# Attention scores on half of TensorE's rows for each head, with two padded query buffers for the row maxima

### Which function is being tuned?

```python
qkv = h @ W_qkv + b_qkv
q, k, v = qkv.reshape(b, l, 3, H, D)...          # H = 16, D = 18, l = 1024
scores = einsum('blhd,bmhd->bhlm', q * D ** -0.5, k)
attn = softmax(scores, axis=-1)
o = einsum('bhlm,bmhd->blhd', attn, v)
# layer 2 also normalises q and k over the 18 features of each head
```

### Which lines change?

The stacked query tile `qr` loses its slice for each head: two heads now share a slice, head 0 and 2 in partitions 0 to 54, heads 1 and 3 in partitions 64 to 118, with no zeros and no clearing. A score matmul takes only the 55 rows of its head (54 for the maxima of the third layer), in the lower or the upper half of the array. The maxima of the first two layers still take all 128 rows with a padded query tile, of which there are now two, used in turn by the parts; the order of the max tasks goes head by head within a block of queries and keys rather than block by block within a head.

```diff
@@ -652,6 +652,7 @@
     STAGE = 2 if few else 1
     STACKS = 4 if few else 2
     MROW = 3 * HD
+    rows_of = lambda h, n: slice(64 * (h % 2), 64 * (h % 2) + n)
     f = lambda ap: ap.bitcast(F32)
     with ExitStack() as ph:
         tag = f"a{l}_"
@@ -680,8 +681,8 @@
         ql = [sb(f"ql{i}", [P, queries], F32R) for i in range(STAGE)]
         kh = [sb(f"kh{i}", [P, SEQ], F32R) for i in range(2)]
         kl = [sb(f"kl{i}", [P, SEQ], F32R) for i in range(STAGE)]
-        qz = None if few else sb("qz", [P, 4, QW], F32R)
-        qr = [sb(f"qr{i}", [P, 4, queries], F32R) for i in range(STACKS)]
+        qz = [] if few else [sb(f"qz{i}", [P, 4, QW], F32R) for i in range(2)]
+        qr = [sb(f"qr{i}", [P, 2, queries], F32R) for i in range(STACKS)]
         kr = [sb(f"kr{i}", [P, 2, SEQ], F32R) for i in range(STACKS)]
         rows_v = slice(0, HP + 1)
         one = kr[1][rows_v, 0, 0:P] if norm else sb("one", [HP + 1, P], F32R)[:, :]
@@ -710,7 +711,7 @@
         qr_in = [sem(f"qr_in{i}") for i in range(STACKS)]
         kr_in = [sem(f"kr_in{i}") for i in range(STACKS)]
         m_in = [sem(f"m_in{i}") for i in range(STACKS * HALVES)]
-        z_in = [sem(f"z_in{h}") for h in range(4)]
+        z_in = [sem(f"z_in{i}") for i in range(2)]
         block = ph.enter_context(nc.Block())

         PIECES = (slice(0, QUADS * P), slice(QUADS * P, QK), slice(QK, NW))
@@ -718,6 +719,11 @@
         tile_of = lambda n, j: n * NT + j
         SMALL = 16 * (4 if norm else 3)

+        def max_tile(e):
+
+            pair, h = divmod(e, 4)
+            return (h if few else (0, 2, 1, 3)[h]), pair // CPB, pair % CPB
+
         def staged(n, j, high):

             kind, c, w = TILES_QK[j]
@@ -759,23 +765,23 @@
             if n >= STACKS:
                 eng.wait_ge(sc, 2 * TPB * HALVES * (n - STACKS + 1))
             else:
-                eng.wait_ge(ones_ok, 2 * (n + 1))
-
-        def stack_rows(eng, n, stacks, per_head, blocks, done):
+                eng.wait_ge(ones_ok, n + 1)
+
+        def stack_rows(eng, n, stacks, blocks, done):

             for h in range(4):
                 for a, src in enumerate(blocks):
                     at = 64 * (h % 2) + HD * a
-                    eng.dma_start(f(stacks[n % STACKS][at:at + HD, h // (2 // per_head), :]), f(src[HP * h:HP * h + HD, :])).then_inc(
+                    eng.dma_start(f(stacks[n % STACKS][at:at + HD, h // 2, :]), f(src[HP * h:HP * h + HD, :])).then_inc(
                         done[n % STACKS], 16)

         def stack_queries(eng, n):
             hi, lo = qh[n % STAGE], ql[n % STAGE]
-            stack_rows(eng, n, qr, 2, (hi, lo, hi), qr_in)
+            stack_rows(eng, n, qr, (hi, lo, hi), qr_in)

         def stack_keys(eng, n):
             hi, lo = kh[n % 2], kl[n % STAGE]
-            stack_rows(eng, n, kr, 1, (hi, hi, lo), kr_in)
+            stack_rows(eng, n, kr, (hi, hi, lo), kr_in)

         def low_weights(eng, done, i, before=0):

@@ -801,20 +807,20 @@
                 n, half = divmod(g, HALVES)
                 for h in range(4):
                     row = 64 * (h % 2) + MROW
-                    sp.dma_start(f(qr[n % STACKS][row:row + 1, h, half * QW:(half + 1) * QW]).rearrange("o (t c) -> o t c", c=P),
+                    sp.dma_start(f(qr[n % STACKS][row:row + 1, h // 2, half * QW:(half + 1) * QW]).rearrange("o (t c) -> o t c", c=P),
                                  f(mh[h * TPW:(h + 1) * TPW, :])).then_inc(m_in[g % (STACKS * HALVES)], 16)

             def alone(g):

                 n, half = divmod(g, HALVES)
-                if g == 0:
-                    sp.wait_ge(zeros_ok, 1)
+                if g < 2:
+                    sp.wait_ge(zeros_ok, g + 1)
+                else:
+                    after(sp, "max", g - 2, NMX - 1)
                 wait_high(sp, n, half)
                 for h in range(4):
-                    if g:
-                        after(sp, "max", g - 1, (h + 1) * CPB * TPW - 1)
                     head = slice(HP * h, HP * h + HD)
-                    sp.dma_start(f(qz[head, h, :]), f(qh[0][head, half * QW:(half + 1) * QW])).then_inc(z_in[h], 16)
+                    sp.dma_start(f(qz[g % 2][head, h, :]), f(qh[0][head, half * QW:(half + 1) * QW])).then_inc(z_in[g % 2], 16)

             def rows(n):
                 stack_free(sp, n)
@@ -852,13 +858,12 @@

         @block.gpsimd
         def _(pool):
-            if not few:
-                pool.memset(f(qz[:, :, :]), 0.0).then_inc(zeros_ok, 1)
+            for z in qz:
+                pool.memset(f(z[:, :, :]), 0.0).then_inc(zeros_ok, 1)
             low_weights(pool, w_lo, 0)
             low_weights(pool, w_lo, 1, 3)
             for n in range(QUADS):
                 for i in (range(STACKS) if n == 0 else ()) if norm else range(n, min(n + 1, STACKS)):
-                    pool.memset(f(qr[i][:, :, :]), 0.0).then_inc(ones_ok, 1)
                     pool.memset(f(kr[i][:, :, :]), 1.0).then_inc(ones_ok, 1)
                 for j, (kind, c, w) in enumerate(TILES_QK):
                     i = tile_of(n, j)
@@ -906,8 +911,7 @@
                 kind, c, w = TILES_QK[j]
                 if kind == "q" and n >= STAGE:
                     if not few:
-                        for h in range(4):
-                            act.wait_ge(z_in[h], 16 * ((n - 1) * HALVES + c + 1))
+                        act.wait_ge(z_in[c], 64 * n)
                     wait_stacked(act, n - STAGE)
                 elif n >= 2:
                     wait_stacked(act, n - 2)
@@ -1026,7 +1030,8 @@
                 elif kind == "max":
                     if e == 0 and n:
                         dve.wait_ge(comb, n)
-                    r = dve.tensor_reduce(mx[:, e // CPB, e % CPB:e % CPB + 1], ps, AX, ALU.max)
+                    h, t, c = max_tile(e)
+                    r = dve.tensor_reduce(mx[:, h * TPW + t, c:c + 1], ps, AX, ALU.max)
                 elif kind == "turn":
                     if n:
                         wait_maxima(dve, n - 1)
@@ -1046,7 +1051,7 @@
             def bias_rows():

                 if norm:
-                    dve.wait_ge(ones_ok, 4)
+                    dve.wait_ge(ones_ok, 2)
                 dve.memset(f(bv), 0.0).then_inc(one_ok, 1)
                 dve.wait_ge(one_ok, 1)
                 for row in (0, HP):
@@ -1141,18 +1146,18 @@
                     r = spread_heads(ps, rdev, TPC * e, TPC)
                 elif kind == "max":
                     unit, half = divmod(n, HALVES)
-                    h, t, c = e // (CPB * TPW), e // CPB % TPW, e % CPB
+                    h, t, c = max_tile(e)
                     tokens, keys = slice(half * QW + t * P, half * QW + (t + 1) * P), slice(c * CH, (c + 1) * CH)
                     if few:
                         if e == 0:
                             wait_stacked(pe, unit)
-                        r = pe.matmul(ps, qr[unit][:, h, tokens], kr[unit][:, h // 2, keys], start=True, stop=True)
+                        rows = rows_of(h, MROW)
+                        r = pe.matmul(ps, qr[unit][rows, h // 2, tokens], kr[unit][rows, h // 2, keys], start=True, stop=True)
                     else:
                         if e == 0:
                             wait_high(pe, unit, NT - 1)
-                        if t == 0 and c == 0:
-                            pe.wait_ge(z_in[h], 16 * (n + 1))
-                        r = pe.matmul(ps, qz[:, h, t * P:(t + 1) * P], kh[unit % 2][:, keys], start=True, stop=True)
+                            pe.wait_ge(z_in[n % 2], 64 * (n // 2 + 1))
+                        r = pe.matmul(ps, qz[n % 2][:, h, t * P:(t + 1) * P], kh[unit % 2][:, keys], start=True, stop=True)
                 elif kind == "turn":
                     pe.wait_ge(comb, n + 1)
                     r = pe.transpose(ps[0:4 * TPW, 0:P], top[:, :], k["ident"][:, :])
@@ -1177,8 +1182,9 @@
                 for h in (2 * pr, 2 * pr + 1):
                     if at == 0 and RING + h in plan.opened:
                         after(pe, *plan.bank_user[plan.opened[RING + h]])
-                    r = pe.matmul(psS[:, h, 0:QW], kr[n % STACKS][:, h // 2, kt * P:(kt + 1) * P],
-                                  qr[n % STACKS][:, h, half * QW:(half + 1) * QW], start=True, stop=True)
+                    rows = rows_of(h, MROW + 1)
+                    r = pe.matmul(psS[:, h, 0:QW], kr[n % STACKS][rows, h // 2, kt * P:(kt + 1) * P],
+                                  qr[n % STACKS][rows, h // 2, half * QW:(half + 1) * QW], start=True, stop=True)
                 r.then_inc(sc, 1)

             def weigh(at):
```

### What does the profiler show before the change?

One profiled execution on the slowest core, in us unless ns is written; L12 is line 12 of the kernel. 1 busy time (PEld: TensorE's weight loads), 2 busy tenths in 40 slices (PEclk: granted clock), 3 DMA queues, 4 the chain that ended last, 5 costly groups with the idle time before them and its releaser, 6 DMA issues. The chain is left out here.

```text
span 1538.1 us, 20284 instructions; the slowest of 8 cores (1516.7 to 1538.1 us)
## 1 busy us (share of the span) xinstructions
PE 1293.9 (84%) x7383; PEld 874.4 (57%) x7383; DVE 892.4 (58%) x2026; ACT 666.6 (43%) x1066; POOL 290.2 (19%) x246
## 2 busy tenths in 40 slices
PE   4778867899999977879899868999999956959895
PEld 1333436555555457778799755655555445956454
DVE  4777858576767253664633566565657345372624
ACT  2333315255556623222233343456565633344463
POOL 1001007000020022450500141101010021047313
PEclk9999968899999977877779888899999977989897
DMA  7212100111202033202000002020202031003120
GB/s 197 71 43 64 36 1 13 43 37 39 53 5 51 1 101 143 81 0 82 1 0 1 1 0 55 4 53 4 52 4 52 1 108 62 1 1 73 45 87 30
DMA packets 21434, 65.26 MB, mean 42 GB/s; under 512 B 6890, under 2 KB 10946, under 8 KB 19416
## 3 DMA queue, kind: packets, MB, share of 16 engines
q1 hardware_dynamic: 19032, 60.43, 13.8%
q0 software_dynamic: 2304, 3.54, 1.0%
HBM read 42.54 MB, written 0.33 MB: 28 GB/s over the span
## 5 line engine op out<-in xcount | busy, mean ns | idle before, releaser
L1029 DVE TENSOR_REDUCE a_stats<-a_psM 128x1 f32<-128x512 f32 x520 | 332.6, 684 | 131.2 <-PE a_psM L1155 114.4
L894 ACT ACTIVATE a_shared<-a_psS 128x1024 f32<-128x1024 f32 (+1 forms) x320 | 285.6, 937 | 209.6 <-PE a_psS L1180 208.9
L1180 PE MATMUL a_psS<-a_qr,a_kr 128*128 128x512 f32 (+1 forms) x640 | 191.7, 391 | 4.7 <-DMA a_qr<-a_mh 3.6
L1669 DVE TENSOR_TENSOR g_gl<-g_g,g_gh 128x512 fp32r<-128x512 f32 (+1 forms) x99 | 79.6, 805 | 197.8 <-ACT g_g L1637 197.6
L1155 PE MATMUL a_psM<-a_kh,a_qz 128*128 128x512 f32 x469 | 180.2, 429 | 8.2 <-ACT a_t L955 4.2
L1194 PE MATMUL a_psO<-a_shared,a_v 128*32 128x512 f32 (+1 forms) x1280 | 159.8, 572 | 1.0 <-ACT a_shared L894 1.0
L1155 PEld LDWEIGHTS a_psM<-a_kh,a_qz 128*128 128x128 f32 x469 | 82.7, 190 | 114.4 <-DVE a_stats L1029 85.5
L1180 PEld LDWEIGHTS a_psS<-a_qr,a_kr 128*128 128x128 f32 x640 | 115.2, 194 | 47.6 <-ACT a_shared L894 19.4
L1636 ACT ACTIVATE g_gh<-g_psU,f_b1e 128x512 fp32r<-128x512 f32 (+1 forms) x63 | 41.5, 659 | 127.8 <-PE g_psU L1698 127.7
L1713 PE MATMUL g_psA<-f_W2H,g_gh 128*128 128x288 f32 x234 | 73.1, 313 | 14.6 <-DVE g_gl L1669 7.7
L449 PE MATMUL r_psR<-r_A,r_sel 128*128 128x288 f32 (+42 forms) x128 | 43.9, 425 | 46.3 <-DVE r_A L355 39.0
(11 more groups left out here) (323 smaller groups left out, 2543.8 us busy)
## 6 DMA issues: line engine op xcount, KB each, us to landing
r_wc<-in_w_cond SPq DMA_DIRECT2D x8, 1306.1 KB
f_raw<-in_w SPq DMA_DIRECT2D x5, 1728.0 KB, 9.3
f_raw<-in_w SPq DMA_DIRECT2D x6, 1296.0 KB, 12.0
room<-in_wqkv SPq DMA_DIRECT2D x3, 2304.0 KB, 10.4
a_qr<-a_qh SPq DMA_DIRECT2D x64, 72.0 KB
a_kr<-a_kh SPq DMA_DIRECT2D x64, 72.0 KB
a_qz<-a_qh SPq DMA_DIRECT2D x64, 36.0 KB
a_qr<-a_ql SPq DMA_DIRECT2D x32, 72.0 KB
```

The costliest lines, as they stand in the source:

```text
L894: act.activation(probs[kt % 2][:, 2 * pr:2 * pr + 2, :], psS[:, 2 * pr:2 * pr + 2, 0:QW], ACT.Exp, scale=SCALE).then_inc(ex, 1)
L1029: r = dve.tensor_reduce(mx[:, e // CPB, e % CPB:e % CPB + 1], ps, AX, ALU.max)
L1180: r = pe.matmul(psS[:, h, 0:QW], kr[n % STACKS][:, h // 2, kt * P:(kt + 1) * P], qr[n % STACKS][:, h, half * QW:(half + 1) * QW], start=Tr ...
L1669: dve.tensor_tensor(gl[:, g % GS, :], g32[:, g % GS, :], gh[:, g % GS, :].bitcast(F32), ALU.subtract).then_inc(glow, 1)
```

### How long did it take before?

| what | value |
|---|---|
| median time of 3 executions | 1536.56 us |
| lowest time | 1535.56 us |
| span of the profiled execution, slowest core (core 7) | 1538.1 us |
| spans of the eight cores in that execution | 1516.7 to 1538.1 us |
| TensorE busy | 1293.9 us (84%) |
| VectorE busy | 892.4 us (58%) |
| ScalarE busy | 666.6 us (43%) |
| GpSimd busy | 290.2 us (19%) |
| max matmuls of layers 1 and 2, L1155 (469 records) | 180.2 us busy |
| reductions to maxima, L1029 (520) | 332.6 us busy |
| score matmuls, L1180 (640) | 191.7 us busy |
| weigh matmuls, L1194 (1280 records) | 159.8 us busy |

### Faster or slower?

Change in run time: +1.8%.

The changed kernel takes 1564.93 us (median), the kernel before 1535.87 us in the same rounds. Some of these executions ran in a slower state, with a lower granted clock on one die; the ratio of the others is 1.0178, with a 95% interval of 1.0149 to 1.0207: the change costs about 27 us.

What follows compares the result with a forecast made beforehand. TensorE was taken to bound the steady step of the first two layers. Pairing saves 59 us, tiling visits cost 51 us, leaving about 8 us; with 3 us from the third layer the forecast was 1526 us, range 1484 to 1568 us.

Steps and rivals of the forecast that it cites:

- The pace of the stretch: First two layers, 128 steps: TensorE sets the 3.04 us step; VectorE, needing 2.48 us for four maxima, follows.
- The saving: First two layers' score pairs: both heads stream at once, saving 0.46 us a step, 59 us over 128 steps.
- The cost of the tilings: First two layers: two new tiling visits a step, each 0.20 us for entering and leaving, cost 0.40 us, 51 us in all.
- The sum: First two layers: 59 us saved against 51 us for tiling visits leaves a gain of about 8 us.
- The third layer: Its 32 steps, with maxima sharing the new tiling, gain an estimated 0.1 us each, 3 us.
- The strongest way to slower: Score pairs: second head's weights load exposed, another 0.20 us, so pairs save nothing; 51 us uncompensated, near 1588 us; slower: 0.21.

### Why the prediction missed

The prediction put the changed kernel at 1526 us, a gain of 11 us; it became slower by about 27 us. That the 1565 us still lie inside the stated range of 1484 to 1568 us is owed to its width and not to the reasoning. The main cause is TensorE's change of tiling, that is, of the rows and columns of the array that a matmul uses. With the scores on half rows and the maxima on all rows, work of different tilings alternates within each step of the first two layers, and every stretch of one tiling starts about 0.20 us late: the steady step grew from 3.04 to 3.39 us. With only the scores, and the maxima of the third layer, put back on all rows the kernel took 1531 us instead of 1565, and its step 3.04 us; with the maxima of the first two layers moved to half rows as well, so that in a steady step nothing alternates but the weighing, it took 1511 us; with the same half-row matmuls merely grouped, 1520 us.

- **The pace of the stretch: right.** The prediction took TensorE as the limit of the steady step of 3.04 us, with VectorE close behind at 2.48 us for four maxima. With the maxima on half rows as well TensorE got faster, and the step stopped at 2.70 us with VectorE busy for 2.48 us of it.
- **The saving: right.** It expected a pair of heads to stream together, 0.46 us a step. In the trace a half-row pair shows as one record of 0.50 us, as long as a single matmul, and four grouped scores held TensorE for 0.66 us where four full-row scores, grouped in the kernel before, held it for 0.93 us (504.73 to 505.66). The 0.27 us between them are, within rounding, the two saved streams of 0.23 us less one change of tiling of 0.20 us.
- **The cost of the tilings: the mechanism was right, its size was half of what it is, and this is the step that failed.** The prediction read from a lone maximum between two 32-column operations (0.43 us instead of 0.23 us) that entering and leaving together cost 0.20 us, and charged 0.20 us for each of the two score pairs of a step, 0.40 us. But 0.20 us is what one stretch pays, and the work that comes back afterwards pays it again. In the trace after, the half-row pair holds TensorE for 0.44 us and the full-row maximum behind it for 0.43 us. Four stretches more a step make 0.80 us; less the 0.46 us saved, 0.34 us are left, and the measured step grew by 0.35 us (3.04 to 3.39 us). Taking two changes out again by grouping gave back 0.40 us a step.
- **The sum.** The prediction put 8 us of gain on the first two layers; their score loops grew by 15.6 and 17.8 us. That is less than 128 times 0.35 us (45 us), because only steps with four maxima among their scores pay in full. In layer 1 on core 0, a step that also holds a block of 32-column matmuls grew by 0.14 us (4.26 to 4.40 us), and the last eleven steps, with one maximum in all, went from 26.9 to 25.0 us. Part of the growth is clock: averaged over the loop, the granted clock fell from 1.00 to 0.99 in layer 1 and from 0.98 to 0.95 in layer 2 (medians of the cores), and in layer 2 on core 0 a step of 3.39 us took 4.37 us where the clock stood at 0.83 (1000 to 1010 us). If for each step the shortest of the eight cores is taken, before and after, the two layers grow by 28 us; by this estimate about 5 of the 33 us go with the clock.
- **The third layer: right in kind and near in size.** The prediction gave it 3 us; its loop fell by 4.5 us (61.5 to 57.0 us), its step from 1.71 to 1.48 us. There maxima and scores share the half-row tiling, so the same score matmuls are a gain, in spite of a lower clock at the start of that loop (below).
- **The strongest way to slower: right in direction, wrong in its mechanism.** It feared that the second head's weights load exposed behind the first's. The two half-row loads appear together in 0.19 us, as long as one load alone, while two full-row loads took 0.30 us. What was exposed was the first load of every stretch, on the way back as on the way in.

The Trainium skill, "TensorEngine Tiling (Array Packing)", section "Key Properties", states that changing the tiling mode, not just the tile, drains TensorE. The trace agrees: at each change the next weights start to load only with their matmul, after 0.25 us or more without a load, and the stretch starts 0.20 us late. The Trainium skill, "TensorE: Matmul & The Clock Gate", section "Part 3: Packing small matmuls — row/col tiling", states that small matmuls, each placed in its own tile of the array, run concurrently. The trace agrees here too (two heads in one record of 0.50 us), and with scores and maxima both on half rows the kernel took 1.7% less than the one before.

### What carries over to other kernels?

Moving matmuls to part of the array's rows pays by how many of them stand next to each other in that tiling, not by how many there are: count the stretches, charge about 0.2 us to each start, in both directions, and compare with the 0.23 us that a paired 512-column matmul saves (both at full clock, as measured here). If other work stands between them, either bring it into the same tiling or group the packed matmuls; both turned this loss of 1.8% into a gain, of 1.7% and 1.1%. When a price is read from a lone visit in a trace, ask whether the work that follows the visit pays as well.

### What did the runs show of the hardware?

Two half-row weight loads for different halves of the array overlapped: two in 0.19 us, as against 0.30 us for two on all rows.

The granted clock fell at the entry of the third layer. The busy time per stretch of 10 us there (PE, PEld, DVE, ACT, POOL), with the granted clock, after the change:

```profile
1440.00:1450.00 10.00, 4.30 (x21) 2.52 (x19) 6.11 (x11) 3.75 (x6) 9.71 (x15) 0.85 0.38 87
1450.00:1460.00 10.00, 9.57 (x47) 4.52 (x47) 6.26 (x10) 4.44 (x8) 5.72 (x12) 0.50 0.46 105
1460.00:1470.00 10.00, 8.92 (x58) 4.48 (x57) 5.92 (x11) 4.06 (x8) 0.00 (x0) 0.50 0.06 15
```

and before it on the same core:

```profile
1420.00:1430.00 10.00, 9.36 (x51) 5.76 (x51) 6.32 (x11) 4.51 (x8) 7.79 (x14) 0.78 0.40 94
1430.00:1440.00 10.00, 7.94 (x63) 4.93 (x63) 6.75 (x12) 4.55 (x9) 0.00 (x0) 1.00 0.13 30
```

After the change the clock stood at 0.50, the 1.2 GHz level, for 20 us at the start of that loop, behind a stretch in which TensorE was busy for 4.3 of 10 us and stood still for 3.98 us until the first maxima were in place; before it stood at 0.78 and then at 1.00, behind 4.84 busy us of 10 and a wait of 3.81 us. On this core the same step, of two maxima, four scores and the weighing, took 2.17 us at the low clock (weigh at 1462.91 to weigh at 1465.08) and 1.48 us at full clock, so that the third layer's gain of 4.5 us is what is left after this loss.

The lower clock goes with the half rows and not with the wait alone. In each of the three kernels whose third layer works on half rows (the changed one, the one with all maxima on half rows, the one with grouped scores) the clock was 0.50 over the first 10 us of that loop on all eight cores; in each of the three whose third layer works on all rows (the kernel before, the same with grouped scores, the changed one with scores put back) it was 0.74 to 0.86. The wait ahead of it was 3.1 to 4.0 us in both kinds on cores 0 and 3. Why half rows bring the lower clock stays open.
